# Transposing the normalised y by DMA instead of on TensorE, with the first FFN units and the row sums in another order

**Profile.** The page is one execution under the profiler, slowest core; times in us unless marked ns, Lnnn a source line. Parts: engine busy times, 40 slices in busy tenths (PEclk is TensorE's granted clock), DMA queues, the critical chain, the costliest instruction groups (busy, mean ns, idle before and its releaser), DMA issues.

```text
span 3056.9 us, 46107 instructions; the slowest of 8 cores (3050.8 to 3056.9 us)
## 1 busy us (share of the span) xinstructions
PE 2974.7 (97%) x16192; PEld 1558.3 (51%) x16192; DVE 1447.7 (47%) x1872; ACT 1015.1 (33%) x1789; POOL 118.7 (4%) x221
## 2 busy tenths in 40 slices
PE   5899999999999999999989999999999999999998
PEld 4646556465665646556434444444444444444443
DVE  6855564756556465664877321421531422830023
ACT  3664453635445363453744311111111111000011
POOL 1100000000000000000100000000000000001000
PEclk9999999999999999999999999999999999999999
DMA  8810100201011010100664434334343343555558
GB/s 133 129 32 18 29 18 5 39 11 32 18 22 25 5 32 18 30 17 5 125 141 138 97 71 82 69 73 80 69 77 75 69 81 62 96 107 100 93 123 194
DMA packets 74233, 201.79 MB, mean 66 GB/s; under 512 B 34208, under 2 KB 37280, under 8 KB 62752
## 3 DMA queue, kind: packets, MB, share of 16 engines
q0 software_dynamic: 31248, 151.53, 28.9%
q1 hardware_dynamic: 42768, 47.32, 5.4%
HBM read 326.75 MB, written 23.59 MB: 115 GB/s over the span
## 4 chain that ended last, share of the span: by engine, by line
PE 92%; DVE 4%; issue 1%; DMA 1%; ACT 1%; DVEq 0%; POOL 0%; ACTq 0%; POOLq 0%
PE ps L650 29%; PE ps L425 14%; PE ps L440 13%; PE ps L661 10%; PE ps L554 7%; PE ps L497 7%; PE ps L710 4%; PE ps L432 3%; PE ps L579 3%; DVE st L903 1%; DVE ACC L954 1%; DMA xin<-x_all 1%; PE ps L630 1%; PE ps L448 1%; DVE hid L1037 0%
## 5 line engine op out<-in xcount | busy, mean ns | idle before, releaser
L650 PE MATMUL ps<-yT,W 128*128 128x512 bf16 x4096 | 906.2, 379 | 0.9 <-ACT yT L830 0.9
L954 DVE TENSOR_TENSOR ACC<-ACC,PT 128x1024 f32<-128x1024 f32 x480 | 585.9, 1221 | 389.6 <-ACT PT L782 383.2
L782 ACT ACTIVATE PT<-ps 128x512 bf16<-128x512 f32 x1024 | 555.7, 595 | 641.1 <-PE ps L497 628.2
L650 PEld LDWEIGHTS ps<-yT,W 128*128 128x128 bf16 x4096 | 400.9, 98 | 484.9 <-issue 3.0
L425 PE MATMUL ps<-xnT,WK 128*128 128x512 bf16 x2048 | 510.9, 379 | 1.1 <-ACT KT L723 1.1
L440 PE MATMUL ps<-WV,xnT 128*128 128x256 bf16 x4096 | 491.6, 273 | 0.0
L440 PEld LDWEIGHTS ps<-WV,xnT 128*128 128x128 bf16 x4096 | 400.6, 98 | 94.3 <-issue 0.2
L1028 DVE TENSOR_TENSOR HP<-SIL,ps 128x512 bf16<-128x512 bf16 x128 | 88.0, 688 | 625.2 <-PE ps L650 619.0
L661 PE MATMUL ps<-W,hid 128*128 128x512 bf16 x1536 | 332.5, 379 | 4.1 <-DVE hid L1038 4.1
L425 PEld LDWEIGHTS ps<-xnT,WK 128*128 128x128 bf16 x2048 | 200.5, 98 | 240.7 <-issue 2.3
L497 PE MATMUL ps<-QT,KT 128*128 128x512 bf16 x1024 | 306.4, 379 | 4.8 <-ACT PT L782 3.7
(11 more groups left out here) (70 smaller groups left out, 1343.9 us busy)
## 6 DMA issues: line engine op xcount, KB each, us to landing
W<-w POOLq DMA_DIRECT2D x64, 1024.0 KB, 8.7
W<-w POOLq DMA_DIRECT2D x56, 512.0 KB, 5.4
xin<-x_all POOLq DMA_DIRECT2D x32, 512.0 KB, 7.5
WV<-wv POOLq DMA_DIRECT2D x8, 1024.0 KB, 10.7
WK<-wk POOLq DMA_DIRECT2D x16, 512.0 KB, 6.1
WQ<-wq POOLq DMA_DIRECT2D x16, 512.0 KB, 5.1
WO<-wo POOLq DMA_DIRECT2D x16, 512.0 KB, 16.5
XR<-x_all SPq DMA_DIRECT2D x8, 1024.0 KB, 8.5
```

Source lines behind the costliest of these rows:

```text
L650: last = e.matmul(bank(2 * w + n % 2), W13[g % 4][:, (w * NJ + kj) * 128:(w * NJ + kj + 1) * 128], yT[:, kj * SP + hh * 512:kj * SP + (hh ...
L782: e.activation(PT[n % 3][:, hh * 512:(hh + 1) * 512], bank((2 * n + hh) % 3), AF.Exp, bias=EXP_SHIFT, scale=EXP_SCALE).then_inc(s_exp, 1)
L954: e.tensor_tensor(ACC[:, :], PT[(n - 1) % 3][:, :] if t == 0 else ACC[:, :], PT[n % 3][:, :], ALU.add).then_inc(s_acc, 1)
```

**Timings so far.**

- median of 3 runs: 3057.28 us (3056.51 to 3057.45)
- profiled execution, its own time: 3058.52 us
- its span, slowest core: 3056.9 us (cores 3050.8 to 3056.9)
- TensorE matmul busy: 2974.7 us, 97%
- VectorE, ScalarE busy: 47%, 33%
- chain that ended last, TensorE's share: 92%
- granted TensorE clock: 0.998 of full speed

**Task.**

```python
# attention: 16 heads of 128; the ring visits the same keys and values, so it is a plain softmax
q, k, v = (h @ w.T + b for w, b in ((wq, bq), (wk, bk), (wv, bv)))
attn = softmax(q @ k.T / sqrt(128)) @ v
y = x + layernorm(attn @ wo.T + bo)
# FFN on the normalised y
h = layernorm(y)
hidden = silu(h @ W1.T) * (h @ W3.T)      # 8192 wide
out = y + layernorm(fwht(hidden) @ W2.T)  # Walsh-Hadamard transform along the 8192
```

**Patch.** SyncE issues 16 DMA transposes of 128x128 for every row tile, from YN straight into yT, each counting on a semaphore of its row tile. `turn` on TensorE and `turned` on ScalarE go. FFN begins with four units of the first half instead of three, and ScalarE does `silu(2)` ahead of the last row tile's norm. In attention the row sums stand one step later (steps 2 and 7 instead of 1 and 6), and what follows them on VectorE and ScalarE with them.

```diff
--- before.py
+++ after.py
@@ -52,10 +52,9 @@
 PROJ.append(woven([("k", NH - 1, c) for c in range(5, NCH)], [0, 8, 15], 26))
 
 
-UP = [(0, 0), (1, 0), ("T", 6), (2, 0), ("T", 7), (0, 1), (1, 1), (2, 1)]
-UP += [(g, hh) for g in range(3, NGH - 2) for hh in range(2)]
-UP += [(NGH - 2, 0), (NGH - 1, 0), (NGH - 2, 1), (NGH - 1, 1)]
-UNITS = [u for u in UP if u[0] != "T"]
+UNITS = [(0, 0), (1, 0), (2, 0), (3, 0), (0, 1), (1, 1), (2, 1), (3, 1)]
+UNITS += [(g, hh) for g in range(4, NGH - 2) for hh in range(2)]
+UNITS += [(NGH - 2, 0), (NGH - 1, 0), (NGH - 2, 1), (NGH - 1, 1)]
 UNIT_AT = {u: n for n, u in enumerate(UNITS)}
 
 TILE_DONE = [max(UNIT_AT[(g, 0)], UNIT_AT[(g, 1)]) + 1 for g in range(NGH)]
@@ -255,8 +254,7 @@
         s_y = sem("s_y")
         s_yst = [sem(f"s_yst{i}") for i in range(3)]
         s_yn = sem("s_yn")
-        s_ytp = sem("s_ytp")
-        s_ytev = sem("s_ytev")
+        s_yt = [sem(f"s_yt{i}") for i in range(NT)]
         s_w13 = [sem(f"s_w13_{i}") for i in range(4)]
         s_w2 = [sem(f"s_w2_{i}") for i in range(8)]
         s_gate = sem("s_gate")
@@ -366,6 +364,12 @@
                 e.wait_ge(s_ost[1], 16 * (SPILL // 2))
                 for h in range(SPILL):
                     e.dma_start(out=OT[:, h * SP:(h + 1) * SP], in_=ot_d[h]).then_inc(s_ot, 16)
+                def transposes(i):
+                    e.wait_ge(s_yn, i + 1)
+                    for kj in range(NJ):
+                        e.dma_start(out=yT[:, kj * SP + i * 128:kj * SP + (i + 1) * 128], in_=YN[i % 2][:, kj * 128:(kj + 1) * 128],
+                                    transpose=True).then_inc(s_yt[i], 16)
+
                 for i in range(NT):
                     if i == 0:
                         e.wait_ge(s_vmm, 8 * 16)
@@ -374,8 +378,10 @@
                     e.dma_start(out=XR[:, :], in_=x_all[i * 128:(i + 1) * 128, :]).then_inc(s_xr, 16)
                     if i > 0:
                         e.dma_start(out=y_d[(i - 1) * 128:i * 128, :], in_=OY[(i - 1) % 3][:, :]).then_inc(s_yst[(i - 1) % 3], 16)
+                        transposes(i - 1)
                 e.wait_ge(s_y, NT)
                 e.dma_start(out=y_d[(NT - 1) * 128:NT * 128, :], in_=OY[(NT - 1) % 3][:, :]).then_inc(s_yst[(NT - 1) % 3], 16)
+                transposes(NT - 1)
                 for j in range(3):
                     e.wait_ge(s_yst[j], 16 * len(range(j, NT, 3)))
                 for c in range(3):
@@ -565,8 +571,8 @@
                             scores(h, t + 1)
                         elif h + 1 < NH:
                             scores(h + 1, 0)
-                        if h > 0 and t in (1, 6):
-                            sums(h - 1, t // 6)
+                        if h > 0 and t in (2, 7):
+                            sums(h - 1, t // 7)
                         if t in PROJ[h]:
                             project(h, t)
                         accumulate(h, t)
@@ -580,14 +586,6 @@
                                         WO[:, h * D + dc * 512:h * D + (dc + 1) * 512], start=(h == 0), stop=(h == NH - 1))
                     if h1 == NH:
                         last.then_inc(s_o, 1)
-
-                def turn(i):
-                    e.wait_ge(s_yn, i + 1)
-                    for jb in range(4):
-                        q = 4 * i + jb
-                        if q >= 2:
-                            e.wait_ge(s_ytev, q - 1)
-                        four(6 + q % 2, YN[i % 2][:, jb * 512:(jb + 1) * 512], s_ytp)
 
                 FIRST = (0, 1, 2, 6)
                 e.wait_ge(s_exp, 2 * NH * TAU)
@@ -616,11 +614,6 @@
                         else:
                             e.wait_ge(s_oev, 4 + k - 5)
                         project_out(i, dc, k % 6, 0, NH)
-                    if i >= 2:
-                        if i == 2:
-
-                            e.wait_ge(s_oev, 4)
-                        turn(i - 2)
 
 
                 def hadamard(n):
@@ -630,16 +623,11 @@
                     e.matmul(bank(4 + n % 2), h128[:, :], HP[n % 2][:, :], start=True, stop=True).then_inc(s_had, 1)
 
                 e.wait_ge(s_oev, 4 * NT - 1)
-                n = 0
-                for g, hh in UP:
-                    if g == "T":
-                        turn(hh)
-                        continue
+                for n, (g, hh) in enumerate(UNITS):
                     e.wait_ge(s_w13[g % 4], 16 * (g // 4 + 1))
-                    if hh == 0 and g == 0:
-                        e.wait_ge(s_ytev, 16)
-                    if hh == 1 and g == 0:
-                        e.wait_ge(s_ytev, 32)
+                    if g == 0:
+                        for i in range(4 * hh, 4 * hh + 4):
+                            e.wait_ge(s_yt[i], 16 * NJ)
                     if n == 1:
 
                         e.wait_ge(s_oev, 4 * NT)
@@ -653,7 +641,6 @@
                         last.then_inc(s, 1)
                     if n > 0:
                         hadamard(n - 1)
-                    n += 1
 
                 def down(c, j, i):
                     if c > 0 and j == 0:
@@ -676,7 +663,7 @@
                     for i in range(NT // 2):
                         down(0, j, i)
                     if j == 3:
-                        hadamard(n - 1)
+                        hadamard(len(UNITS) - 1)
                 e.wait_ge(s_sil, len(UNITS))
                 e.wait_ge(s_hp, len(UNITS))
                 e.wait_ge(s_hev, len(UNITS))
@@ -796,8 +783,8 @@
                                 query_out(hp, c, b)
                             else:
                                 key_out(hp, c, b)
-                        if h > 0 and t in (7, 13):
-                            biased(h - 1, t // 13)
+                        if h > 0 and t in (8, 14):
+                            biased(h - 1, t // 14)
                     e.wait_ge(s_pv, TAU * (h + 1))
                     if h > 0:
                         e.wait_ge(s_ob, 2 * h)
@@ -818,21 +805,11 @@
                     b = st_at(ln_y(i))
                     e.wait_ge(s_nm, ln_y(i) - 31)
                     if i >= 2:
-                        e.wait_ge(s_ytp, 4 * (i - 1))
+                        e.wait_ge(s_yt[i - 2], 16 * NJ)
                     e.activation(YN[i % 2][:, :], OY[i % 3][:, :], AF.Identity,
                                  bias=st[:, b + 29:b + 30], scale=st[:, b + 28:b + 29]).then_inc(s_yn, 1)
 
-                def turned(i):
-                    y3 = yT[:, :].rearrange("p (j n) -> p j n", n=SP)
-                    for jb in range(4):
-                        q = 4 * i + jb
-                        e.wait_ge(s_ytp, q + 1)
-                        e.activation(y3[:, 4 * jb:4 * jb + 4, i * 128:(i + 1) * 128],
-                                     bank(6 + q % 2).rearrange("p (j n) -> p j n", n=128), AF.Copy).then_inc(s_ytev, 1)
-
                 for i in range(NT):
-                    if i >= 2:
-                        turned(i - 2)
                     root(ln_o(i))
                     first_norm(i)
                     if 0 < i < NT - 1:
@@ -860,13 +837,13 @@
                 second_norm(NT - 2)
                 silu(1)
                 hadamard_out(0)
-                turned(NT - 2)
+                silu(2)
                 root(ln_y(NT - 1))
                 second_norm(NT - 1)
-                silu(2)
                 hadamard_out(1)
-                turned(NT - 1)
-                for n in range(3, len(UNITS)):
+                silu(3)
+                hadamard_out(2)
+                for n in range(4, len(UNITS)):
                     silu(n)
                     hadamard_out(n - 1)
                 n = len(UNITS)
@@ -955,9 +932,9 @@
                                             ALU.add).then_inc(s_acc, 1)
                         if h < NH - 1 and h % 2 == 1 and t % 2 == 1:
                             value_out((h + 1) // 2, t // 2)
-                        if h > 0 and t in (1, 2, 3, 4, 7, 8, 9, 10):
-
-                            k, u = h - 1, t - 1 if t < 5 else t - 3
+                        if h > 0 and t in (2, 3, 4, 5, 8, 9, 10, 11):
+
+                            k, u = h - 1, t - 2 if t < 6 else t - 4
                             e.wait_ge(s_sum, 2 * k + u // 4 + 1)
                             if u % 4 == 0 and k + u > 0:
 
@@ -970,7 +947,7 @@
                                 e.wait_ge(s_of, 2 * k + hh + 1)
                                 half = OF[:, hh * 512:(hh + 1) * 512]
                                 e.tensor_tensor(half, half, RC[:, :], ALU.mult).then_inc(s_on, 1)
-                        if h == NH and t == 10:
+                        if h == NH and t == 11:
                             break
                     if h < NH:
                         e.wait_ge(s_acc, (TAU - 1) * (h + 1))
```

**Forecast.** TensorE was taken to bound the kernel: 3057.3 us less 17.7 for identity matmuls and 5.6 for later row sums, plus a 6 us stall for yT, gave 3040 us, range 3031 to 3066 us.

**After the run.** Change in run time: +1.9%.

The changed kernel takes 3117.4 us (3117.4 to 3118.3) against 3056.9 us: slower, ratio 1.019 with a 95% interval of 1.0156 to 1.0225. The loss is clear of noise; whether it is more or less than 2% the interval leaves open. The times in this document are those of undisturbed runs. The profiled execution took 3117.44 us, its slowest core 3115.9 us; before, that span was 3056.9 us. So 59.0 us are to be found, between core 5 before and core 2 after, the slowest core of each.

The account below looks back on a forecast made before the run.

Parts of the forecast that it names:

- about 0.6 us: SyncE's issue of one DMA transpose, taken at nearly twice a plain 0.33 us; 16 take some 11 us.
- no backlog builds up: SyncE in the projection: at about 0.6 us each, a tile's transposes stay within the 14 us of its projection.
- That rival: Transposes one after another: at 1.9 us each near 3180 us, at 1.2 us some 3090 us; slower had chance 0.23.
- TensorE bounds the stage: Whole kernel: TensorE busy 97% of the span, with 92% of the chain of waits; its queue's losses shorten the end.
- 17.7 us of identity matmuls and waits: TensorE: removing 128 identity matmuls on YN saves 11.0 us busy and 6.7 us idle in front of them.
- the later row sums: Attention on TensorE: row sums one step later save up to the 5.6 us spent waiting for LO.
- The stall of 6 us: FFN's fifth unit waits 6 us: 16 transposes of row tile 7 take some 11 us, with 5 us left for them.

**Why the prediction was wrong.**

It forecast 3040 us (3031 to 3066); 3117.4 us were measured, slower by 1.9%.

The main cause: SyncE is held 1.23 us (median) by each DMA transpose, so the 16 of a row tile take 21 to 24 us where the projection makes a row tile in 14 us. The 128 transposes, with the few other transfers of that queue, occupy SyncE from 1593 to 1773 us, and FFN's fifth unit, which needs the last of them, begins at 1774.5 us instead of 1717.0 us: 57.5 of the 59.0 us between the two profiles. With the same 128 transfers made as plain copies, in the same queue and order (yT then holds its blocks untransposed), the kernel took 3048.3 us.

Point by point:

- That a transpose costs SyncE "about 0.6 us" is the step that failed. No row showed a transpose, and the guess, nearly twice a plain issue, was put as the likeliest case. Measured are 1.23 us in the median, and 1.41 us all in (180 us for 128). "Nearly twice" does fit a plain copy of the block's shape, which takes 0.60 us, but by luck: the plain issue meant was the 0.33 us of a load of XR (the rows of x for the residual) from memory.
- That "no backlog builds up" fell with it. The pace decides: 16 transposes at 1.35 us each, gaps included, against 14 us. With 8 of the 16 blocks transposed and the rest in one plain copy, SyncE needed some 12.6 us per tile, its other transfers included, and the kernel took 3052.0 us, ratio 0.9981 (0.9959 to 1.0002). So there is no loss at half the number, and 60 us at the whole.
- The range ended at 3066 us and so had no room for a backlog, although the prediction gave 0.23 to a slower kernel and priced the backlog at 3090 us and more.
- That rival, transposes one after another on the queue, is what happened, though it is their issues and not their landings (2.4 us each) that follow one another. Its price for 1.2 us each, 3090 us, was low by 27 us. At 16 x 1.2 us for each of eight tiles the transposes take 154 us, from about 1599 to 1753 us; with the gaps between the transposes and the loads and stores of the same queue they took 180 us, from 1593 to 1773 us. It also put the fifth unit's start before the change at 1708.5 us; that was the fourth's, and the fifth began at 1717.0 us.
- That TensorE bounds the stage, and that 17.7 us of identity matmuls and waits leave it, was right, but most of it came back even with cheap issues. With plain copies in place of the transposes (3048.3 us), TensorE waited 5.1 us for the last row tile and 3.3 us for VectorE's product in the Hadamard step, and two units took 8.29 and 9.97 us instead of 7.07 us, 4.1 us more. That leaves 5.2 us; against the old kernel with only the later row sums (3053.4 us) the stretch from the projection to FFN's sixth unit is 3.9 us shorter on the slowest cores (165.45 and 169.33 us).
- The same run tests the rest of the sum, for its issues took the 0.60 us that the prediction assumed: 3048.3 us, not 3040. The stall of 6 us was about right (5.1 us). The 3.3 and 4.1 us stood in no term, and the later row sums were put at 5.6 us; alone in the old kernel they gave about 4 us, ratio 0.9986 (0.9974 to 0.9997).
- What the prediction did not see is that the load of XR stands behind the transposes in SyncE's order, 60.1 us of waits of VectorE. It looks like the cause and is not: with XR loaded from GpSimd's queue these waits fell to 1.5 us and the time stayed at 3117.57 us (one run), because FFN's fifth unit then waited 50.5 us in one piece.

The Trainium skill, Advanced Engine Details and Errata, section X-Bar Transpose (TRN2), says: "TRN2 transpose DMAs are as fast as regular DMAs". For the landing the runs agree (2.4 us against 2.3 us for the plain copy of the same block); for the issuing engine's time they do not (1.23 against 0.60 us), and it is that time which bounded this kernel.

**What to carry to other kernels.**

Price a stream of small DMAs by the time that each holds the engine that issues it, taken for the same kind and shape of transfer, and compare the sum with the pace of the stage. The landing, 2.4 us for a transpose and 2.3 us for a plain copy here, does not tell the two apart. Where no row shows the operation, a guess of its price belongs in the range and not in the middle of it, above all when a threshold (here 14 us per row tile) lies within a factor of two. When a queue is full from end to end, taking another kind of transfer out of it can move the wait and not the end, as it did here with XR.

**What the runs showed of the hardware.**

- Plain copies were paid by instruction rather than by bytes: a plain copy of one 128x128 block held SyncE 0.60 us, and one plain copy of 8 such blocks, 256 KB, 0.61 us. Whether a transpose of a larger block in one instruction is cheaper per block was not tried, nor whether a second issuing engine would help.
- The issue of an XR load rose from 0.33 us to 0.52 us where it followed 16 transposes, and to 0.54 us behind 16 plain copies.
- Stalls of TensorE cost more than their length: behind a wait of 8.94 us a row tile took 16.05 us instead of 13.98 us. In the changed kernel the mean granted clock was 0.75 from 1640 to 1703 us, where TensorE was busy half of the time, a mix of its two levels of 1.2 and 2.4 GHz; from 1593 to 1640 us, with hardly a stall, it was 1.00 (columns: busy us of each engine, granted clock, DMA share, GB/s):

```profile
1593.00:1640.00 47.00, 45.56 (x209) 20.62 (x212) 27.31 (x51) 11.48 (x10) 0.00 (x0) 1.00 0.32 82
1640.00:1703.00 63.00, 31.85 (x120) 12.76 (x121) 33.72 (x59) 11.48 (x10) 0.00 (x0) 0.75 0.46 124
```
